# Projection stage of a Mamba and mixture-of-experts layer: second set of load buffers, loads issued one pass ahead

**Profiler page.** One profiled execution on the slowest core, in us unless ns is written; L12 is line 12 of the kernel. 1 busy time (PEld: TensorE's weight loads), 2 busy tenths in 40 slices (PEclk: granted clock), 3 DMA queues, 4 the chain that ended last, 5 costly groups with the idle time before them and its releaser, 6 DMA issues.

```text
span 8110.7 us, 43758 instructions; the slowest of 8 cores (8040.5 to 8110.7 us)
## 1 busy us (share of the span) xinstructions
PE 3801.1 (47%) x16512; PEld 2022.9 (25%) x16512; DVE 4786.6 (59%) x1408; ACT 1400.7 (17%) x1270; POOL 247.3 (3%) x252
## 2 busy tenths in 40 slices
PE   3887232232332220344353443534443558676767
PEld 2766222222222220112121111211111123232322
DVE  0211076686687679779798898988953322322222
ACT  0111032232232232112121121211210000000000
POOL 0000000000000000000000000000000000000000
PEclk9998666666666665667676776767776779898888
DMA  6433877666766750220202202022011067576665
GB/s 98 111 115 120 117 118 103 92 103 105 114 83 109 114 99 10 41 57 0 57 0 57 53 4 57 0 57 42 15 47 62 31 122 138 110 129 118 121 126 102
DMA packets 468236, 640.80 MB, mean 79 GB/s; under 512 B 33886, under 2 KB 361950, under 8 KB 448046
## 3 DMA queue, kind: packets, MB, share of 16 engines
q0 software_dynamic: 380816, 352.01, 28.3%
q1 hardware_dynamic: 87214, 285.99, 14.6%
HBM read 796.49 MB, written 134.87 MB: 115 GB/s over the span
## 4 chain that ended last, share of the span: by engine, by line
DVE 50%; DMA 20%; PE 15%; ACT 7%; another core or an unknown queue 5%; issue 3%; DVEq 0%; SPq 0%; ACTq 0%; POOLq 0%; POOL 0%
DVE h_b L121 27%; DVE dBu L121 9%; DMA wr<-WrT 9%; DVE y_acc L121 8%; ACT dAb L121 4%; PE PP L965 4%; DMA sres_b<-sres_sp 2%; PE PP L412 2%; PE PP L786 1%; PE PP L467 1%; PE PP L427 1%; DMA gbc_b<-gbc_b 1%; ACT sres_b L121 1%; DMA Cb_b<-W_dt 1%
## 5 line engine op out<-in xcount | busy, mean ns | idle before, releaser
L121 DVE TENSOR_TENSOR_SCAN h_b<-dAb,dBu 128x4112 f32<-128x4112 f32 x256 | 2233.6, 8725 | 245.2 <-ACT dBu L121 225.2
L701 PE MATMUL PP<-y_acc,sid 128*128 128x512 f32 x2048 | 1196.6, 750 | 1792.8 <-DVE y_acc L121 1792.8
L563 PE MATMUL PP<-y_acc,Cb_b 128*128 128x256 bf16 x4096 | 685.7, 340 | 1505.9 <-DMA Cb_b<-W_dt 771.7
L121 DVE TENSOR_TENSOR dBu<-du_b,Bb_b 128x4096 f32<-128x4096 f32 x256 | 1132.9, 4425 | 26.7
L701 PEld LDWEIGHTS PP<-y_acc,sid 128*128 128x128 f32 x2048 | 488.6, 246 | 2500.3 <-issue 2500.3
L121 ACT ACTIVATE dAb<-d_b,A_bc 128x4096 f32<-128x4096 f32 x256 | 950.4, 3713 | 752.1 <-DMA sres_b<-sres_sp 378.7
L965 PE MATMUL PP<-ue,wr 128*128 128x512 bf16 x4096 | 923.6, 388 | 212.1 <-DVE ue L121 113.2
L563 PEld LDWEIGHTS PP<-y_acc,Cb_b 128*128 128x128 bf16 x4096 | 489.8, 121 | 1677.9 <-issue 1533.5
L965 PEld LDWEIGHTS PP<-ue,wr 128*128 128x128 bf16 x4096 | 404.4, 100 | 733.0 <-issue 280.7
L121 DVE TENSOR_TENSOR y_acc<-h_b,Cb_b 128x4096 f32<-128x4096 f32 x128 | 566.5, 4426 | 13.7 <-DVE h_b L121 0.5
L121 ACT ACTIVATE carry<-h_b 128x16 f32<-128x16 f32 x256 | 58.7, 229 | 2927.8 <-DVE h_b L121 2927.8
(11 more groups left out here) (97 smaller groups left out, 1912.4 us busy)
## 6 DMA issues: line engine op xcount, KB each, us to landing
Cb_b<-W_dt POOLq DMA_DIRECT2D x128, 1024.0 KB, 12.0
wr<-WrT POOLq DMA_DIRECT2D x64, 2048.0 KB, 14.8
u_sp<-u_b SPq DMA_DIRECT2D x20, 2048.0 KB, 7.6
u_b<-u_sp SPq DMA_DIRECT2D x20, 2048.0 KB, 17.6
d_sp<-sres_b POOLq DMA_DIRECT2D x16, 2048.0 KB, 11.7
d_b<-d_sp SPq DMA_DIRECT2D x16, 2048.0 KB, 9.8
Bb_b<-bc_hbm SPq DMA_DIRECT2D x16, 2048.0 KB, 35.0
xib_sp<-xib_b SPq DMA_DIRECT2D x16, 1024.0 KB, 8.6
```

Source lines behind the costliest of these rows:

```text
L121: inst = fn(*a, **k)
L563: cT.inc(te.matmul(pb[bb][:, 0:TA], slab[:, kt * 256 + i * 128: kt * 256 + (i + 1) * 128], xib2[:, kt * TA:(kt + 1) * TA], start=(kt == 0) ...
L701: cT.inc(te.matmul(PP[:, zb * 512:(zb + 1) * 512], sid128[:], y_acc[:, zb * 512:(zb + 1) * 512], start=(n == 0), stop=(n == NST - 1)), 1 i ...
```

**Old kernel.**

| What | Value |
|---|---|
| time, median of 2 runs | 8163.47 us (8158.56 to 8168.38) |
| profiled execution, its own time | 8112.25 us |
| its span, slowest core (0) | 8110.7 us |
| spans of the 8 cores | 8040.5 to 8110.7 us |
| mean granted TensorE clock, core 0 | 0.734 |
| busy: TensorE, VectorE, ScalarE | 3801.1, 4786.6, 1400.7 us |
| projection matmuls, line 786 | x512, 120.6 us busy |
| stage three on core 0: first load issued, last transpose begun | 6005.2, 6510.5 us |

**Task.**

```python
def _L0_attn_ref(x, W_in, conv_w, conv_b, W_xproj, W_dt, b_dt, A_log, D_param, W_out):
    x_and_res = x @ W_in                      # D 1024 -> 2 x 2048
    xi, res = jnp.split(x_and_res, 2, axis=-1)
    ...
    y = ys.transpose(1, 0, 2) + xi * D_param  # ys: the state scan over all tokens
    y = y * jax.nn.silu(res)
    return y @ W_out                          # 2048 -> 1024

def _L0_ffn_ref(u, centroids, expert_biases, Wr, br, Ws, bs):
    raw_scores = jnp.einsum('bsd,ed->bse', u, centroids)     # 16 experts
    s = jax.nn.softmax(raw_scores + expert_biases, axis=-1)
    topk_vals, topk_idx = jax.lax.top_k(s, TOP_K)            # TOP_K = 2
    g_topk = jnp.sum(jax.nn.one_hot(topk_idx, N_r, dtype=s.dtype) * topk_vals[..., None], axis=-2)
    ...
    return u + routed + shared

x = _layernorm(x + _L0_attn_ref(x, ...), axis=-1)
x = _layernorm(x + _L0_ffn_ref(x, ...), axis=-1)
```

**Patch.** Stage three gets a second buffer for each thing that it loads (`sres_b` seen as bf16 for g, `du_b` for x) and for the sum (`resid2`), and a function `c_loads` that issues the three loads of a pass on the sync engine without waiting between them, each after the last reader of its buffer. Pass `cc` first issues the loads of pass `cc + 1`. The scores, which went through `sres_b`, have a small buffer `sc_b` of their own, and the two waits at the end of a pass are gone. `rB` is a rotation of 4 semaphores, already used in the scan stage.

```diff
@@ -754,9 +754,9 @@
         esC = contextlib.ExitStack()
         sbC = lambda n, s, t: esC.enter_context(nc.sbuf_tensor(n, s, t))
         wout = sbC("wout", [128, CT * D], BF16)
-        xc_b = d_b
-        resid = u_b
         gbig = sbC("gbig", [128, CT * TC], BF16)
+        resid2 = sbC("resid2", [128, DT * TC], F32)
+        sc_b = sbC("sc_b", [16, TC], F32)
         sT_b = sbC("sT_b", [128, 4 * NST], F32)
         m_b = sbC("m_b", [128, 8], F32)
         msk_b = sbC("msk_b", [128, NST], U8)
@@ -766,32 +766,50 @@
         wout_L = cL.n
         te.wait_ge(cS.sem, consts_S)
         ve.wait_ge(cS.sem, consts_S)
+        xc_par = [d_b, du_b]
+        gb_par = [gbig[:], sres_b[:].bitcast(BF16)[:, 0:CT * TC]]
+        rs_par = [u_b, resid2]
+        ldc_tok = [None, None]
+        mmend_par = [0, 0]
+        evacV_par = [0, 0]
+
+        def c_loads(cc):
+            par = cc % 2
+            rB.begin()
+            syE.wait_ge(cT.sem, mmend_par[par])
+            gv3 = gb_par[par].rearrange("p (c t) -> p c t", t=TC)
+            rB.dma(syE, out=gv3[:, :, 0:TA],
+                   in_=g_sp[NRE + 2 * cc].rearrange("p (c t) -> p c t", t=TA))
+            rB.dma(syE, out=gv3[:, :, TA:TC],
+                   in_=g_sp[NRE + 2 * cc + 1].rearrange("p (c t) -> p c t", t=TA))
+            syE.wait_ge(cV.sem, evacV_par[par])
+            rB.dma(syE, out=xc_par[par][:].rearrange("p (k t) -> p k t", t=TC),
+                   in_=xT.rearrange("(k p) t -> p k t", p=128)[
+                       :, :, TH + cc * TC:TH + (cc + 1) * TC])
+            ldc_tok[par] = rB.tok()
+
+        c_loads(0)
         for cc in range(NCC):
-            w0 = TH + cc * TC
-            gv3 = gbig[:].rearrange("p (c t) -> p c t", t=TC)
-            cS.inc(sy.dma_start(out=gv3[:, :, 0:TA],
-                                in_=g_sp[NRE + 2 * cc].rearrange("p (c t) -> p c t", t=TA)), 16)
-            cS.inc(sy.dma_start(out=gv3[:, :, TA:TC],
-                                in_=g_sp[NRE + 2 * cc + 1].rearrange("p (c t) -> p c t", t=TA)), 16)
-            cS.inc(sy.dma_start(
-                out=xc_b[:].rearrange("p (k t) -> p k t", t=TC),
-                in_=xT.rearrange("(k p) t -> p k t", p=128)[:, :, w0:w0 + TC]), 16)
-            ldc_S = cS.n
-            te.wait_ge(cS.sem, ldc_S)
+            par = cc % 2
+            if cc + 1 < NCC:
+                c_loads(cc + 1)
+            te.wait_ge(*ldc_tok[par])
             te.wait_ge(cL.sem, wout_L)
-            ve.wait_ge(cS.sem, ldc_S)
+            ve.wait_ge(*ldc_tok[par])
             for mt in range(DT):
                 b = acquire_bank()
                 for kt in range(CT):
                     cT.inc(te.matmul(pb[b][:, 0:TC],
                                      wout[:, kt * D + mt * 128: kt * D + (mt + 1) * 128],
-                                     gbig[:, kt * TC:(kt + 1) * TC],
+                                     gb_par[par][:, kt * TC:(kt + 1) * TC],
                                      start=(kt == 0), stop=(kt == CT - 1)), 1 if kt == CT - 1 else 0)
                 ve.wait_ge(cT.sem, cT.n)
-                cV.inc(ve.tensor_add(resid[:, mt * TC:(mt + 1) * TC], pb[b][:, 0:TC],
-                                     xc_b[:, mt * TC:(mt + 1) * TC]))
+                cV.inc(ve.tensor_add(rs_par[par][:, mt * TC:(mt + 1) * TC], pb[b][:, 0:TC],
+                                     xc_par[par][:, mt * TC:(mt + 1) * TC]))
                 release_bank(b, cV)
-            emit_ln(resid[:], u2_b[:], TC, u2_b[:], stat, mu_bc, rs_bc)
+            mmend_par[par] = cT.n
+            evacV_par[par] = cV.n
+            emit_ln(rs_par[par][:], u2_b[:], TC, u2_b[:], stat, mu_bc, rs_bc)
             ve.wait_ge(cT.sem, cT.n)
             cV.inc(ve.tensor_copy(u2b_b[:], u2_b[:]))
             u2_V = cV.n
@@ -805,7 +823,7 @@
                                  start=(kt == 0), stop=(kt == DT - 1)), 1 if kt == DT - 1 else 0)
             sc_T = cT.n
             ve.wait_ge(cT.sem, sc_T)
-            cV.inc(ve.tensor_scalar(sres_b[0:16, 0:TC], pb[b][0:16, 0:TC],
+            cV.inc(ve.tensor_scalar(sc_b[0:16, 0:TC], pb[b][0:16, 0:TC],
                                     eb_col[:], None, ALU.add))
             release_bank(b, cV)
             raw_A = cV.n
@@ -813,7 +831,7 @@
             te.wait_ge(cV.sem, raw_A)
             for tb in range(4):
                 cT.inc(te.transpose(pb[bT][:, tb * NST:(tb + 1) * NST],
-                                    sres_b[0:16, tb * 128:(tb + 1) * 128], sid16[:]),
+                                    sc_b[0:16, tb * 128:(tb + 1) * 128], sid16[:]),
                        1 if tb == 3 else 0)
             ve.wait_ge(cT.sem, cT.n)
             cV.inc(ve.tensor_copy(sT_b[:], pb[bT][:, 0:4 * NST]))
@@ -857,8 +875,6 @@
             cA.inc(se.activation(out=gates_r[:, cc * TC:(cc + 1) * TC],
                                  in_=pb[bG][0:16, 0:TC], func=AF.Copy))
             release_bank(bG, cA)
-            sy.wait_ge(cT.sem, cT.n)
-            sy.wait_ge(cV.sem, cV.n)
 
         cA.inc(se.activation(out=gates_rb[:], in_=gates_r[:], func=AF.Copy))
         sy.wait_ge(cA.sem, cA.n)
```

**Predicted.** It took each output-projection pass as one serial chain, with load transfers fully on the path while all engines idled. From 8163.5 us, minus 62.8 of waits, plus 4 at the head: 8105 us, range 8070 to 8145 us.

**Effect.** Run time went down by 0.85%.

| What | Before | After |
|---|---|---|
| time, median | 8160.1 us (8126.28 to 8173.03, 10 runs) | 8078.08 us (8051.34 to 8133.55, 11 runs) |
| ratio | | 0.9915, 95% interval 0.9889 to 0.9942 |
| span of the profiled run, slowest core | 8110.7 us (core 0) | 8096.8 us (core 7) |
| spans of the 8 cores | 8040.5 to 8110.7 us | 7978.2 to 8096.8 us |
| clock, slowest core | 0.734 | 0.731 |

The change makes the kernel faster by 0.6 to 1.1%, which is 47 to 91 us. The medians alone would say 82 us, the means (8153.8 and 8084.8 us) say 69 us, as the ratio does. The ratio has an interval, and here and in the experiments it leaves out runs in which the chip granted the cores of one die a lower clock and which the medians still count, so it is the one to go by.

A forecast was written before the change was run, and what follows sets the result against it.

The forecast's parts named there:

- all three later waits vanish: Output-projection stage: TensorE's load waits before passes 2 to 4, summing to 62.8 us, should all go.
- The term for the head: Start of the output-projection stage: second pass's 4 MB queue with first loads and weights, adding 4 us, at most 17 us.
- A term that was missing: Projections of the output-projection stage: no change forecast, as nothing else moves; one projection was listed at 30.08 us.
- The rival that the clock falls: Projections: TensorE, resting less, gets the lower clock, up to 30 us more per pass, about 8240 us; no separate chance.
- unchained issue hardly matters: Loads of the output-projection stage: the forecast sum held no term for issuing them without waiting between them.

**Why the prediction was right.**

The main cause of the measured gain is overlap: the loads of passes 2 to 4, three waits of 21 us in which no engine worked, are off the path. Those of passes 3 and 4 run under the routing of passes 1 and 2, those of pass 2 run beside the output weights at the head of the stage. The waits of TensorE for loads went from 117.3 us in four to 62.9 us in one. The stage, from the issue of the output weights to the issue of the gates store, went from 508.8 to 451.0 us (medians of 8 cores). With the loads put back into their own pass, all else as changed, it took 491.8 us, and the whole kernel could not be told from the one before (ratio 0.9999, interval 0.9975 to 1.0023).

- **Size.** The forecast was 8105 us, 58.8 us less than before, from 62.8 us of waits removed and 4 us added at the head. The stage lost 57.8 us. The kernel lost 47 to 91 us by the interval of its ratio, 0.9889 to 0.9942. This holds the 57.8; that the middle of it, 69 us, is larger can't be put down to any part of the profile, as the stages ahead (5967.8 and 5977.5 us) and behind (1601.0 and 1602.8 us) did not get shorter. The measured median, 8078.08 us, lies 27 us under the forecast and only 8 us inside its range of 8070 to 8145 us. No part of the mechanism accounts for these 27 us. They are of the size by which whole runs scatter: those of the changed kernel lie between 8051.34 and 8133.55 us.
- **That all three later waits vanish.** The prediction let the loads start behind the `u2` store of the pass two before their own, with the whole routing part for about 21 us of transfer. So it came, and with much to spare: with a single set of buffers and the loads issued only behind the projection, the stage took 443.9 us and no pass waited. The Trainium skill, page "DMA: Bandwidth & Descriptors", section "Rules for kernel authors", has this as issuing a transfer early and waiting for its semaphore late; the trace agrees, with 63 us of waits gone.
- **The term for the head was too small.** The prediction put 4 us, since the second pass's loads stand behind the first pass's in their own queue, and named 17 us as the most. It was 8.4 us: the head, from weight issue to first matmul, took 42.9 us instead of 34.5 in the median of the cores, the weights landing after 42.5 us instead of 33.8. With those loads held until the weights were there, it was 34.3 us again. The reasoning looked at the order within one queue only. The weights come through another queue, and with 4 MB more in the sync queue they shared the DMA engines with it for longer. By the Trainium skill, page "DMA: Bandwidth & Descriptors", section "Queues, rings and completion order", each engine takes turns between the queues that have work for it. The trace agrees so far as that the two queues' shares of the 16 engines' time between 6030 and 6080 us were 49.1% and 48.7%.
- **A term that was missing.** The prediction left the projections as they were. On core 7 the four of them took 120.8 us before (30.59 + 30.06 + 30.02 + 30.14) and 117.7 us after (30.16 + 28.60 + 28.91 + 29.98). On this core the terms then close: -63.0 us of waits, +8.3 at the head, -3.1 in the projections make -57.8, and the stage went from 509.0 to 451.5. The errors of the two terms, 4.4 and 3.1 us, nearly cancelled, and so by luck the sum came out better than its parts.
- **The rival that the clock falls.** The strongest case for a slower kernel was that TensorE, with less rest, would be held at its lower clock in the projections, up to 30 us a pass. It did not happen: they got a little shorter. In the first 4 us of the second pass's projection the granted clock was 0.75 (core 7), and 1.00, the upper of its two levels, right after. Before, it was 0.50, the lower level, in the 4 us window at the start of that projection (core 0), after 21 us of rest, then 0.85 and 1.00. The Trainium skill, page "TensorE: Matmul & The Clock Gate", section "Part 1: The HAM clock gate", says that the throttled clock is the default and that activity releases it; these rows point that way. The four projections together took 119.0 to 120.8 us on the 8 cores before and 115.9 to 117.7 after. With the waits put back (15.8 us each) they took 119.6 us in the median. In the three other kernels without waits they took 117.1 to 117.4 us. So the 3 us go with the missing waits. How is not shown: the fourth projection of core 7, without a wait too, still began at 0.50 and took 29.98 us.
- **That unchained issue hardly matters.** The prediction gave it no term. Alone it is worth 17.0 us (stage 491.8 us against 508.8, with each pass loading for itself), as the three transfers then hold up the projection for 15.7 us instead of 21.1. Beside the overlap it is worth nothing: with each load waiting for the one before it, but a pass ahead, the stage took 443.9 us.

**What to carry to other kernels.**

When a stage repeats load, compute and a tail of short operations, issue the next loads as soon as their buffers are free, which here was right behind the projection, with one set of buffers; look for a second set only if a wait is left. Hold such early loads back at the head of a stage, where they compete with the transfer that releases the first work: here that was the difference between 451.0 and 443.2 us. And when a gain is under 1%, measure the stage from two of its own instructions on every core, since here the 8 cores of one run agreed on it within 3.3 us before and 0.8 us after, where their whole spans differed by 70 and 119 us.

**What was not expected.**

The sync engine itself takes longer to issue a load while much is outstanding. At the head of the kernel after, it spent 20.16 us on issuing the second pass's two 1 MB loads of g, 18.2 us of it on one of them. The 4 MB of weights and the 4 MB of the first pass had been issued in the 8 us before. From its timeline on core 7 (start us, us, engine, line, operation, out and in, count):

```profile
6041.56 20.16 SPq L97 DMA_DIRECT2D sres_b<-g_sp  x2
```

With the same two loads held until the weights had landed, issuing them took 2.59 us (core 6):

```profile
6080.63 2.59 SPq L97 DMA_DIRECT2D sres_b<-g_sp  x2
```

Right behind a 2 MB store, as in the later passes, a pair took 6.9 us. What the engine waits for meanwhile, a full queue or something else, no view shows. It cost nothing here, as its next job, the `u2` store, came about 90 us later. In a kernel whose sync engine has an urgent store to issue, an early load could delay it.
